# Second FFN of a two-layer transformer: moving the next tokens' scaling, the mixed units' turning and the router's top-4 steps to other units

## The chip, the cores and the metric

The kernel runs as one program on one core of a Trainium2 chip. The metric is device time in microseconds (us) for one launch. A core has five engines that work side by side, each with its own queue of instructions taken strictly in order: TensorE (PE, matmuls and transposes), VectorE (DVE), ScalarE (ACT), GpSimd (POOL) and SyncE (SP, which here only issues DMAs). They wait for each other through semaphores. PE's matmuls write to PSUM banks, which DVE and ACT read.

## The reference, cut to what matters

Two layers follow each other, each with a cross-attention and a feed-forward part (FFN). The change is in the FFN of the second layer, on 2048 tokens of width 256:

```python
probs = jax.nn.softmax(xt @ w_router, axis=-1)              # 128 experts
topk_p, topk_idx = jax.lax.top_k(probs, TOPK)               # TOPK = 4
topk_w = topk_p / (jnp.sum(topk_p, axis=-1, keepdims=True) + EPS)
gate = (xt @ w_gate).reshape(T, K, I)                       # K = 8 units of I = 128
up = (xt @ w_up).reshape(T, K, I)
basis = jax.nn.silu(gate) * up
mix_sel = mix[topk_idx]                                     # (T, 4, 8)
mixed = jnp.einsum('tek,tki->tei', mix_sel, basis)
down = jnp.einsum('tei,ih->teh', mixed, w_down)
out = jnp.einsum('teh,te->th', down, topk_w * expert_scale[topk_idx])
out = out + jax.nn.silu(xt @ shared_w_gate) * (xt @ shared_w_up) @ shared_w_down
```

Since `w_down` is the same for all experts, the kernel first adds up each token's eight units with weights that the router gives, and applies `w_down` once.

## The kernel before, in words

Everything is ordered by hand: each engine has its own function, which emits its instructions in a fixed order, and semaphore waits (`wait_ge`) tie the engines together. Products in high precision are done as three fp16 matmuls (high x high, high x low, low x high; the helper `product`, lines 311 to 313), so each fp32 operand exists as a high and a low half.

The second FFN works on four groups of 512 tokens (`c` = 0 to 3, `NG` = 4, `TG` = 4 tiles of 128 tokens each). The function `group1(c, following)`, which exists once for ACT, DVE and PE, goes through ten units (`u` = 0 to 9, `U1` = 10). A unit is on PE twelve matmuls of 512 columns: six into a gate bank (`pS`) and six into an up bank (`pP`). ACT then takes the silu of the gate bank (line 867, `gate1`), and DVE multiplies it with the up bank (line 1593, `hidden1`, which counts `m_h`). The banks are double: PE may start unit u when DVE has done `hidden1` of unit u - 2. Units 0 and 1 are the shared FFN; units 2 to 9 are two halves for each of the four token tiles, which DVE adds up with the router's weights (`mix1`, lines 1610 and 1613; `mixed_sum`, line 1621, every second unit).

Around the units lie the other steps of a group, each at a given unit:

- PE `transpose_mixed(c - 1)` (line 2276) turns the mixed sums of the group before, once DVE's last `mixed_sum` has counted `m_mixed`. ACT `mixed_hi` (line 871) and DVE `mixed_lo` (line 1627) make its two halves, and PE `down_mixed(c - 1)` multiplies with `w_down`; DVE `update1` (line 1632) adds the result to `x`.
- PE `transpose_tokens(c + 1)` (line 1897) turns the normalised tokens of the next group, after DVE `group_scales` (line 980) has written them. That step needs the reciprocal deviations, which POOL makes with Newton steps (semaphore `ln_ready`) from DVE's `group_stats` and `guess` at unit 0. ACT and DVE make the halves (`next_tokens_hi`, `next_tokens_lo`).
- Router of the next group: PE `router_logits`; DVE `router_max` (line 1561); ACT `router_exp` (line 884, between two table loads, since exp and silu are in different tables); DVE `router_top` (line 1567, top eight of 128) and `router_chosen` (lines 1579 and 1581, replacing the four chosen by match); PE `turn_weights` (line 2302), which waits for the semaphore `r_w`; ACT `weights_turned` (line 892); PE `mix_weights` (line 2308); DVE `router_mixture` (line 1585).
- PE `down_shared(c)` (products into `bV` and `bM`) needs the halves of units 0 and 1 and `update1` of the group before.

In the trace several tensors appear under the buffer that holds them: the mixed sums and their turned form are `parts`, hidden units are `e`, the second place of the mixed sums is `qq`, the router's exponentials and the chosen ones are `raw`, and normalised tokens are `gxn`.

Of the kernel before, what the change touches and what calls it, by code (L numbers as in the profile page):

```python
# [59 lines left out]
def flamingo_layers(nc, x_in, ctxT_in, gates_in, consts, w0, out):  # L60

    ctx = ExitStack()
    with ctx:
# [503 lines left out]
        def _(act):  # L567
# [295 lines left out]
            def gate1(c, u):  # L863
                act.wait_ge(s["m_g"], c * U1 + u + 1)

                act.wait_ge(s["m_h"], c * U1 + u + 1)
                act.activation(sg[:, u % 2, :], bS[u % 2][:, :], ACT.Silu, scale=1.0 / WS).then_inc(s["m_silu"], 1)  # L867

            def mixed_hi(c):
                act.wait_ge(s["m_mT"], c + 1)  # L870
                act.activation(mT[:, 0], bQ[:, :], ACT.Copy).then_inc(s["m_mhi"], 1)

            def shared_hi(c, u):
                act.wait_ge(s["m_h"], c * U1 + u + 3)

                act.activation(hT[:, u, 0, :], hh32[:, u % 2, :], ACT.Copy).then_inc(s["m_hi"], 1)

            def router_exp(c):
                act.wait_ge(s["r_e"], c + 1)
                if c:  # L880
                    act.wait_ge(s["r_w"], c)
                lgt = (bR if c else bM)[:, :].rearrange("p (t e) -> p t e", t=TG)
                for t in range(TG):
                    last = act.activation(rex[:, t, 0:E1], lgt[:, t, :], ACT.Exp, bias=nrm[:, t:t + 1], scale=1.0 / WS,
                                          accum_out=rsum[:, t:t + 1])
                last.then_inc(s["r_exp"], 1)

            def weights_turned(c):
                act.wait_ge(s["r_wT"], c + 1)
                if c:  # L890
                    act.wait_ge(s["r_c"], c)
                act.activation(WT[:, :], bR[:, :], ACT.Copy).then_inc(s["r_wTc"], 1)

            def next_tokens_hi(c):
                for k in range(KC):
                    act.wait_ge(s["fx_mm"], NG * KC + c * KC + k + 1)
                    act.activation(tokens_of(c)[:, 0, k], TOKENS_1[k][:, :], ACT.Copy).then_inc(s["fx_hi"], 1)

            def group1(c, following):
                for u in range(U1):  # L900
                    gate1(c, u)
                    if u == 0 and c:
                        mixed_hi(c - 1)
                        weights_turned(c)
                    if u in (1, 2):
                        shared_hi(c, u - 1)
                    if u == 2 and c == 0:
                        weights_turned(c)
                    if u == 4 and following:
                        next_tokens_hi(c + 1)  # L910
                    if u == 7 and following:
                        router_exp(c + 1)
# [8 lines left out]
        def _(dve):  # L921
# [8 lines left out]
            def step(ins):  # L930

                dve.wait_ge(s["dve_step"], mark(ins))
# [624 lines left out]
            def router_max(c):  # L1557

                lgt = (bR if c else bM)[:, :].rearrange("p (t e) -> p t e", t=TG)
                dve.wait_ge(s["r_logit"], c + 1)  # L1560
                step(dve.tensor_reduce(rmx[:, :], lgt, AX.X, ALU.max))
                dve.tensor_scalar(nrm[:, :], rmx[:, :], -1.0 / WS, None, ALU.mult).then_inc(s["r_e"], 1)

            def router_top(c):
                dve.wait_ge(s["r_exp"], c + 1)
                for t in range(TG):
                    last = dve.max(top8[:, t, :], rex[:, t, 0:E1])
                step(last)
                step(dve.tensor_reduce(tw[:, :], top8[:, :, 0:4], AX.X, ALU.add))
                step(dve.scalar_tensor_tensor(out=tw[:, :], in0=rsum[:, :], scalar=EPS1, in1=tw[:, :], op0=ALU.mult,  # L1570
                                              op1=ALU.add))
                dve.reciprocal(tw[:, :], tw[:, :])
                step(dve.memset(top8[:, :, 4:8], -1.0))
# [14 lines left out]
            def hidden1(c, u):  # L1588
                dve.wait_ge(s["m_silu"], c * U1 + u + 1)
                dve.wait_ge(s["m_u"], c * U1 + u + 1)  # L1590
                if u in (2, 3):
                    dve.wait_ge(s["m_lo"], c * 2 + u - 1)
                dve.scalar_tensor_tensor(out=hh32[:, u % 2, :], in0=[bPa, bPb][u % 2][:, :], scalar=HS / WS,  # L1593
                                         in1=sg[:, u % 2, :], op0=ALU.mult, op1=ALU.mult).then_inc(s["m_h"], 1)
# [53 lines left out]
            def group1(c, following):  # L1648
                for u in range(U1):
                    hidden1(c, u)  # L1650
                    if u in (1, 2):
                        shared_lo(c, u - 1)
                    if u == 0 and following:
                        dve.wait_ge(s["a_upd"], min((c + 2) * TG // NT, B - 2 if c == 0 else B))
                        group_stats(c + 1)
                        guess(grstd[:, :], gvar[:, :]).then_inc(s["ln_guess"], 1)
                    if u == 0 and c:
                        mixed_lo(c - 1)
                    if u == 1 and c == 0:
                        out_update(B - 1)  # L1660
                    if u == 2:
                        router_mixture(c)
                    if u == 3 and c:
                        update1(c - 1)
                    if u > 2 and u % 2 == 0:
                        mixed_sum(u - 1)
                    if u >= 2:
                        mix1(c, u)
                    if following:
                        if u == 3:  # L1670
                            dve.wait_ge(s["ln_ready"], LN_BATCHES + c + 1)
                            group_scales(c + 1)
                        if u == 5:
                            next_tokens_lo(c + 1)
                        if u == 6:
                            router_max(c + 1)
                        if u == 8:
                            router_top(c + 1)
                        if u == 9:
                            router_chosen(c + 1)  # L1680
                mixed_sum(U1 - 1)
                restart()
# [207 lines left out]
        def _(pe):  # L1890
# [357 lines left out]
            def router_logits(c):  # L2248
                pe.wait_ge(s["fx_lo"], NG * KC + c * KC + KC)
                for t in range(TG):  # L2250
                    for k in range(KC):
                        last = product(pe, (bR if c else bM)[:, t * E1:(t + 1) * E1], [tokens_of(c)[:, j, k, t * P:(t + 1) * P] for j in range(2)],
                                       [wr[j][:, k, :] for j in range(2)], k == 0, k == KC - 1)
                last.then_inc(s["r_logit"], 1)
# [17 lines left out]
            def transpose_mixed(c):  # L2272

                pe.wait_ge(s["m_mixed"], c + 1)
                for t in range(TG):
                    last = pe.transpose(bQ[:, t * P:(t + 1) * P], mixed[:, t, :], ident[:, :])
                last.then_inc(s["m_mT"], 1)
# [34 lines left out]
            def group1(c, following):  # L2312
                for u in range(U1):
                    unit(c, u)
                    if c == 0:
                        if u == 0:
                            out_product(B - 2)
                        if u == 2:
                            out_product(B - 1)
                            turn_weights(c)  # L2320
                        if u == 3:
                            mix_weights(c)
                    else:
                        if u == 0:
                            transpose_mixed(c - 1)
                            turn_weights(c)
                        if u == 1:
                            mix_weights(c)
                        if u == 2:
                            down_mixed(c - 1)  # L2330
                    if u == 4 and following:
                        pe.wait_ge(s["r_cc"], c + 1)
                        if c == 0:
                            pe.wait_ge(s["a_upd"], B)
                        transpose_tokens(c + 1, NG, TOKENS_1)
                    if u == 5:
                        down_shared(c)
                    if u == 6 and following:
                        router_logits(c + 1)

            for slot in range(-1, B):
                b = slot + 1
# [107 lines left out]
```

## Time and profile before

| | |
|---|---|
| median of 3 runs | 1164.63 us (1162.78 to 1167.25) |
| profiled execution | 1165.4 us, its span 1163.6 us |
| PE busy | 1015.1 us (87%) |
| DVE busy | 863.8 us (74%) |
| ACT busy | 606.9 us (52%) |
| POOL busy | 376.1 us (32%) |

The span is the time from the first to the last instruction of the profiled execution. Shares are means over stages with different limits: the second FFN is only the stretch from about 984 us to the end, and what bounds it must be read there. In rows of the timeline, the first number is the start in us from the span's start, the second the duration of the row; `xN` is how many instructions a row merges, and what stands in brackets is the engine's idle time just before and the instruction that ended it. The end of a matmul is modelled, so a matmul's duration is longer than the distance to the next start.

### The profile page before, as it was taken

To read this page: it belongs to the slowest core of one execution; us is meant where nothing else is said; L and a number is where in the kernel's file an instruction comes from. 1 tells how busy PE (TensorE), PEld (TensorE's weight loads), DVE (VectorE), ACT (ScalarE), POOL (GpSimd) and SP (SyncE) were. 2 spreads that over 40 slices of the span, in tenths; PEclk is the share of its full clock that TensorE was granted. 3 is DMA by queue.
4 is the path that set the end of the run, shared out by engine and by line. 5 is a ranking of instruction groups with operands and counts; after the bars stand their busy time and mean duration, and the time that the engine had idled before them with its cause. 6 is when DMAs were issued, how large, how long until landed. Compare 5 with 4: busy or idle time off the path is not lost.

```text
span 1163.6 us, 21550 instructions
## 1 busy us (share of the span) xinstructions
PE 1015.1 (87%) x7628; PEld 712.9 (61%) x7628; DVE 863.8 (74%) x2088; ACT 606.9 (52%) x1406; POOL 376.1 (32%) x672
## 2 busy tenths in 40 slices
PE   3777999999999999978459899999999778787987
PEld 2456878787878788867335565666655344444543
DVE  3668998989898988887734876675746777667555
ACT  2357878787878778878533433232334534233231
POOL 1547465655646374532100022031041432000000
PEclk9689999999999999999979999999999567899888
DMA  7145776565665657567633004003120300000000
GB/s 271 26 122 121 141 170 138 104 132 104 122 125 111 128 103 144 92 127 183 80 77 146 1 1 91 6 19 49 12 55 6 60 18 16 5 1 19 19 1 37
DMA packets 234640, 92.47 MB, mean 79 GB/s; under 512 B 193442, under 2 KB 227364, under 8 KB 233764
## 3 DMA queue, kind: packets, MB, share of 16 engines
q1 hardware_dynamic: 232084, 83.74, 34.5%
q10 hardware_dynamic: 2448, 7.35, 2.5%
q8 instruction: 61, 1.00, 0.4%
q14 instruction: 47, 0.39, 0.1%
HBM read 20.79 MB, written 2.10 MB: 20 GB/s over the span
## 4 chain that ended last, share of the span: by engine, by line
PE 58%; DVE 21%; ACT 8%; issue 7%; DMA 3%; POOL 1%; ACTq 1%; DVEq 0%; POOLq 0%
PE bV L1968 5%; PE pS L311 4%; PE pS L312 4%; PE pS L313 4%; PE pP L311 3%; PE pP L312 3%; PE pP L313 3%; PE bQ L1952 3%; DVE pk L1070 3%; PE bM L311 2%; PE bM L312 2%; PE bM L313 2%; ACT pk L631 2%; PE bR L311 2%; PE bR L313 2%
## 5 line engine op out<-in xcount | busy, mean ns | idle before, releaser
L631 ACT ACTIVATE pk<-p,einvp 128x192 f16<-128x192 f32 (+1 forms) x256 | 109.1, 496 | 74.9 <-DVE einvp L1049 74.9
L1968 PE MATMUL bV<-raw,va 128*128 128x256 f16 x832 | 103.8, 277 | 23.5 <-DMA raw<-pk 16.0
L782 ACT ACTIVATE e<-pS 128x512 f32<-128x512 f32 x64 | 38.1, 596 | 159.2 <-PE pS L313 159.2
L1743 POOL TENSOR_TENSOR qh<-qa,qh 128x512 f16<-128x512 f32 x64 | 74.1, 1158 | 129.6 <-ACT qh L603 129.5
L1070 DVE SCALAR_TENSOR_TENSOR pk<-p,einvp,pk 128x192 f16<-128x192 f32 (+1 forms) x256 | 106.7, 478 | 10.4 <-ACT pk L631 8.8
L1399 DVE SCALAR_TENSOR_TENSOR e<-pP,e 128x512 f32<-128x512 f32 x64 | 44.1, 690 | 89.7 <-PE pP L313 65.4
L1968 PEld LDWEIGHTS bV<-raw,va 128*128 128x128 f16 x832 | 82.0, 99 | 36.2 <-DMA raw<-pk 16.3
L311 PE MATMUL bQ<-xT,parts 128*128 128x256 f16 x244 | 69.8, 286 | 19.6 <-DVE rv L1023 12.1
L1747 POOL TENSOR_TENSOR qa<-qa,qs 128x512 f32<-128x512 f32 x64 | 81.2, 1269 | 0.3
L1952 PEld LDWEIGHTS bQ<-hsel,sq 128*128 128x128 f32 x488 | 62.6, 196 | 25.5 <-DVE qs L1041 22.2
L1952 PE MATMUL bQ<-hsel,sq 128*128 128x2 f32 x488 | 62.9, 251 | 11.9 <-DVE qs L1041 11.2
L311 PE MATMUL bM<-parts,oT 128*128 128x256 f16 x256 | 69.9, 273 | 3.9 <-DVE x L1083 3.9
L613 ACT ACTIVATE p<-pP,ebias,rq 128x320 f32<-128x320 f32 (+1 forms) x128 | 70.8, 556 | 0.8 <-DVE ebias L1061 0.7
L613 ACT ACTIVATE p<-pS,ebias,rq 128x320 f32<-128x320 f32 (+1 forms) x128 | 71.1, 557 | 0.1
L313 PE MATMUL bM<-parts,oT 128*128 128x256 f16 x256 | 70.0, 273 | 0.0
L312 PE MATMUL bM<-parts,oT 128*128 128x256 f16 x256 | 70.0, 273 | 0.0
L313 PE MATMUL bQ<-xT,parts 128*128 128x256 f16 x244 | 69.9, 287 | 0.0
L312 PE MATMUL bQ<-xT,parts 128*128 128x256 f16 x244 | 69.9, 287 | 0.0
L1593 DVE SCALAR_TENSOR_TENSOR e<-pP,e 128x512 f32<-128x512 f32 x40 | 27.5, 689 | 52.6 <-PE pP L313 41.7
L867 ACT ACTIVATE e<-pS 128x512 f32<-128x512 f32 x40 | 23.5, 597 | 80.7 <-PE pS L313 80.6
L1709 POOL TENSOR_TENSOR awork<-arstd 128x4 f32<-128x4 f32 x9 | 1.8, 200 | 189.9 <-DVE arstd L1018 189.5
L623 ACT ACTIVATE oT<-bV 128x512 f16<-128x512 f32 x64 | 38.0, 594 | 45.7 <-PE bV L1968 45.4
(564 smaller groups left out, 3339.7 us busy)
## 6 DMA issues: line engine op xcount, KB each, us to landing
raw<-qh SPq DMA_DIRECT2D x256, 64.0 KB, 2.1
va<-va SPq DMA_DIRECT2D x40, 128.0 KB, 2.9
va<-vC SPq DMA_DIRECT2D x24, 128.0 KB, 3.1
raw<-in_w_q SPq DMA_DIRECT2D x2, 1024.0 KB, 13.6
raw<-in_w_kv SPq DMA_DIRECT2D x2, 1024.0 KB, 13.8
raw<-in_w_o SPq DMA_DIRECT2D x1, 2048.0 KB, 8.3
raw<-in_w_g ACTq DMA_DIRECT2D x1, 2048.0 KB, 9.3
raw<-in_w_u ACTq DMA_DIRECT2D x1, 2048.0 KB, 8.4
```

The costliest lines, as they stand in the source:

```text
L311: pe.matmul(out_ap, lhsT[0], rhs[0], start=first, stop=False, skip_group_check=True)
L312: pe.matmul(out_ap, lhsT[0], rhs[1], start=False, stop=False, skip_group_check=True)
L313: return pe.matmul(out_ap, lhsT[1], rhs[0], start=False, stop=last, skip_group_check=True)
L613: last = act.activation(p[:, n % 2, hh, cols], PAIR_BANKS[n % 2][:, hh, cols], ACT.Exp, bias=ebias[:, n % 2, j:j + 1], scale=rq[:, (n // H ...
L631: last = act.activation(pk[:, n % 2, hh, HI_AT[t]:HI_AT[t] + SPAN[t]], p[:, n % 2, hh, AT[t]:AT[t] + SPAN[t]], ACT.Copy, scale=einvp[:, n ...
L782: act.activation(sg[:, u % 2, :], bS[u % 2][:, :], ACT.Silu, scale=1.0 / WS)\
L1070: last = dve.scalar_tensor_tensor(out=pk[:, n % 2, hh, lo:lo + SPAN[t]], in0=p[:, n % 2, hh, AT[t]:AT[t] + SPAN[t]], scalar=einvp[:, n % 2 ...
L1399: dve.scalar_tensor_tensor(out=hh32[:, u % 2, :], in0=[bPa, bPb][u % 2][:, :], scalar=HS / WS, in1=sg[:, u % 2, :], op0=ALU.mult, op1=ALU. ...
L1743: pool.tensor_tensor(qh[:, m % 2, 1], qa[:, m % 2], qh[:, m % 2, 0], ALU.subtract).then_inc(s["q_lo"], 1)
L1747: pool.tensor_tensor(qa[:, m % 2], qa[:, m % 2], qs[:, :, :], ALU.add).then_inc(s["q_add"], 1)
L1952: last = pe.matmul(q_bank(m)[:, 2 * t:2 * t + 2], sq[:, ab * L + t * P:ab * L + (t + 1) * P], hsel[:, :], start=(ab == 0), stop=(ab == 1), ...
L1968: last = pe.matmul(bV[:, t * 2 * P:(t + 1) * 2 * P], va[:, b % 2, of, cols], pT[:, r, :, turned, :], start=(k == 0), stop=(k == len(terms) ...
```

## The change: what it does

It moves steps between units of the same group and changes no instruction.

- DVE: `router_top` goes from unit 8 to 7 and `router_chosen` from 9 to 8; `group_scales` goes from unit 3 to 2; `mixed_lo` from unit 0 to 2; `update1` from unit 3 to 4.
- PE: `transpose_mixed` goes from before `turn_weights` at unit 0 to behind `mix_weights` at unit 1; `down_mixed` from unit 2 to 3; `down_shared` from unit 5 to 6, ahead of `router_logits`.
- ACT: `mixed_hi` goes from unit 0, ahead of `weights_turned`, to unit 1.

```diff
@@ ACT, group1
                     if u == 0 and c:
-                        mixed_hi(c - 1)
                         weights_turned(c)
                     if u in (1, 2):
                         shared_hi(c, u - 1)
+                    if u == 1 and c:
+                        mixed_hi(c - 1)
@@ DVE, group1
-                    if u == 0 and c:
+                    if u == 2 and c:
                         mixed_lo(c - 1)
...
-                    if u == 3 and c:
+                    if u == 4 and c:
                         update1(c - 1)
...
                     if following:
-                        if u == 3:
+                        if u == 2:
                             dve.wait_ge(s["ln_ready"], LN_BATCHES + c + 1)
                             group_scales(c + 1)
                         if u == 5:
                             next_tokens_lo(c + 1)
                         if u == 6:
                             router_max(c + 1)
+                        if u == 7:
+                            router_top(c + 1)
                         if u == 8:
-                            router_top(c + 1)
-                        if u == 9:
                             router_chosen(c + 1)
@@ PE, group1
                         if u == 0:
-                            transpose_mixed(c - 1)
                             turn_weights(c)
                         if u == 1:
                             mix_weights(c)
-                        if u == 2:
+                            transpose_mixed(c - 1)
+                        if u == 3:
                             down_mixed(c - 1)
...
-                    if u == 5:
+                    if u == 6:
                         down_shared(c)
-                    if u == 6 and following:
-                        router_logits(c + 1)
+                        if following:
+                            router_logits(c + 1)
```

Three places show how the queues change. The first is DVE's queue at the end of a group, units 8 and 9, up to the first hidden unit of the next group. `e<-pP,e` is `hidden1`, `parts<-parts,qq` is `mixed_sum`. Before (the first row is `router_top` of unit 8, the first `e<-pP,e` is unit 9):

```order
L1567 MAX top<-raw 128x8 x4
...
L1573 MEMSET top 128x4x4
L1593 SCALAR_TENSOR_TENSOR e<-pP,e 128x512
...
L1579 MATCH_REPLACE raw<-top,raw 128x132 x4
L1581 TENSOR_TENSOR raw<-raw 128x4x128
L1621 TENSOR_TENSOR parts<-parts,qq 128x128
L936 ISA
L1593 SCALAR_TENSOR_TENSOR e<-pP,e 128x512
```

After (the first row is `router_top` of unit 7, and the `e<-pP,e` rows are units 8, 9 and 0; line numbers are one higher):

```order
L1568 MAX top<-raw 128x8 x4
...
L1574 MEMSET top 128x4x4
L1594 SCALAR_TENSOR_TENSOR e<-pP,e 128x512
...
L1580 MATCH_REPLACE raw<-top,raw 128x132 x4
L1582 TENSOR_TENSOR raw<-raw 128x4x128
L1594 SCALAR_TENSOR_TENSOR e<-pP,e 128x512
...
L1622 TENSOR_TENSOR parts<-parts,qq 128x128
L937 ISA
L1594 SCALAR_TENSOR_TENSOR e<-pP,e 128x512
```

The five rows from `MAX` on now stand ahead of unit 8's hidden unit, and the replacement stands ahead of unit 9's.

The second place is PE's queue around unit 1 of a following group. Before, from the last matmul of unit 0 on; `bQ<-ident,parts` turns the mixed sums, `bR<-ident,raw` the router's choice:

```order
L313 MATMUL pP<-gxT,raw 128x512
L2276 MATMUL bQ<-ident,parts 128x128 x4
L2302 MATMUL bR<-ident,raw 128x128 x4
L311 MATMUL pS<-gxT,raw 128x512
...
L2308 MATMUL bR<-mixp,parts 128x8 x4
L311 MATMUL pS<-wbig,gxT 128x512
```

After:

```order
L313 MATMUL pP<-gxT,raw 128x512
L2303 MATMUL bR<-ident,raw 128x128 x4
L311 MATMUL pS<-gxT,raw 128x512
...
L2309 MATMUL bR<-mixp,parts 128x8 x4
L2277 MATMUL bQ<-ident,parts 128x128 x4
L311 MATMUL pS<-wbig,gxT 128x512
```

The turning of the mixed sums stands one unit and the product of the mix weights later.

The third place is DVE's queue at units 2 to 4 of a group with c > 0. Before, from `router_mixture` (`cc<-bR,tw`) at unit 2 to unit 4's hidden unit:

```order
L1585 TENSOR_TENSOR cc<-bR,tw 128x32
...
L1593 SCALAR_TENSOR_TENSOR e<-pP,e 128x512
L1632 SCALAR_TENSOR_TENSOR x<-bV,gscale,x 128x256 x2
L1632 SCALAR_TENSOR_TENSOR x<-bM,gscale,x 128x256 x2
...
L980 TENSOR_SCALAR gxn<-x,gmv,grstd 128x256 x4
L1593 SCALAR_TENSOR_TENSOR e<-pP,e 128x512
```

After, from `mixed_lo` (`parts<-bQ,parts`) at unit 2 to the update at unit 4:

```order
L1628 TENSOR_TENSOR parts<-bQ,parts 128x512
L1586 TENSOR_TENSOR cc<-bR,tw 128x32
...
L981 TENSOR_SCALAR gxn<-x,gmv,grstd 128x256 x4
L1594 SCALAR_TENSOR_TENSOR e<-pP,e 128x512
...
L1594 SCALAR_TENSOR_TENSOR e<-pP,e 128x512
L1633 SCALAR_TENSOR_TENSOR x<-bV,gscale,x 128x256 x2
L1633 SCALAR_TENSOR_TENSOR x<-bM,gscale,x 128x256 x2
```

The scaling now has one hidden unit, one unit's mixing and the update behind it instead of ahead of it, and `mixed_lo` has come in ahead of it.

## Rows read from the trace of the kernel before

**Rows 1.** Windows: length, busy us of each engine, PEclk (1.00 is 2.4 GHz).

```profile
700.00:890.00 190.00, 188.17 (x1287) 116.92 (x1286) 122.03 (x277) 58.70 (x103) 37.62 (x54) 1.00 0.21 36
984.00:1153.60 169.60, 147.34 (x791) 79.48 (x787) 107.36 (x347) 50.79 (x101) 7.98 (x36) 0.91 0.03 11
```

**Rows 2.** PE's waits from 985 us on: total us, times, longest us.

```profile
PE bQ L2276 <- DVE parts L1621: 13.1, 4, 3.7
PE bQ L1897 <- DVE gxn L980: 6.5, 3, 2.3
```

**Rows 3.** Timeline of PE, the tail's turning of the mixed sums.

```profile
1154.85 0.66 PE L2276 MATMUL bQ<-ident,parts 128*128 128x128 f32 x4 [2.36 <-DVE parts L1621]
```

**Rows 4.** Timeline of PE, from group 0's last unit into group 1's.

```profile
1030.90 0.38 PE L313 MATMUL pP<-raw 128*128 128x512 f16 x1
1034.78 1.11 PE L2276 MATMUL bQ<-ident,parts 128*128 128x128 f32 x4 [3.50 <-DVE parts L1621]
...
1036.55 0.63 PE L311 MATMUL pS<-raw 128*128 128x512 f16 x1
```

**Rows 5.** Timeline of PE, turning of the next tokens in group 1.

```profile
1049.29 0.38 PE L313 MATMUL pP<-wbig,raw 128*128 128x512 f16 x1
1051.92 0.63 PE L1897 MATMUL bQ<-ident,gxn 128*128 128x128 f32 x4 [2.25 <-DVE gxn L980]
...
1052.83 0.38 PE L311 MATMUL pS<-wbig,raw 128*128 128x512 f16 x1
```

**Rows 6.** Windows, each exactly one unit of PE; columns as in rows 1.

```profile
1025.94:1028.53 2.59, 2.59 (x14) 1.17 (x13) 0.92 (x3) 2.12 (x3) 0.00 (x0) 1.00 0.00 0
1009.93:1014.21 4.28, 4.28 (x15) 1.61 (x13) 0.67 (x3) 1.45 (x3) 0.00 (x0) 0.60 0.00 0
1036.55:1039.62 3.07, 3.07 (x13) 1.41 (x12) 1.40 (x8) 1.69 (x3) 1.50 (x8) 0.84 0.00 0
1077.98:1082.51 4.53, 4.53 (x13) 1.78 (x12) 1.41 (x8) 1.71 (x3) 2.39 (x12) 0.57 0.00 0
1095.87:1099.99 4.12, 4.12 (x13) 1.60 (x12) 0.51 (x2) 1.40 (x3) 0.00 (x0) 0.63 0.02 6
1122.33:1126.87 4.54, 4.54 (x14) 1.76 (x13) 0.69 (x1) 1.71 (x3) 0.00 (x0) 0.57 0.01 4
```

**Rows 7.** Timeline of DVE, units 7 to 9 of group 0 and unit 0 of group 1.

```profile
1025.14 0.35 DVE L1613 SCALAR_TENSOR_TENSOR qq<-e,cc,qq 128x128 f32<-128x128 f32 x1
1027.61 0.69 DVE L1593 SCALAR_TENSOR_TENSOR e<-pP,e 128x512 f32<-128x512 f32 x1 [2.12 <-ACT e L867]
...
1029.34 0.86 DVE L1567 MAX8 top<-raw 128x8 f32<-128x128 f32 x4
...
1030.87 0.69 DVE L1593 SCALAR_TENSOR_TENSOR e<-pP,e 128x512 f32<-128x512 f32 x1
...
1032.65 0.09 DVE L1579 MATCH_VALUE_LOAD raw<-top,raw 128x8 f32 x1
...
1033.83 0.69 DVE L1581 TENSOR_TENSOR raw<-raw 128x512 f32<-128x512 f32 x1
1034.44 0.28 DVE L1621 TENSOR_TENSOR parts<-parts,qq 128x128 f32<-128x128 f32 x1
```

**Rows 8.** Timeline of ACT, end of the router's exponentials and next silus.

```profile
1025.46 0.21 ACT L884 ACTIVATION_READ_ACCUMULATOR raw<-bR,nrm 128x1 f32 x1
...
1026.98 1.08 ACT L867 ACTIVATE e<-pS 128x512 f32<-128x512 f32 x2
```

**Rows 9.** Timeline of DVE, units 2 and 3 of group 0.

```profile
1004.51 0.19 DVE L1585 TENSOR_TENSOR cc<-bR,tw 128x32 f32<-128x32 f32 x1 [1.75 <-PE bR L2308]
...
1005.73 0.68 DVE L1593 SCALAR_TENSOR_TENSOR e<-pP,e 128x512 f32<-128x512 f32 x1
...
1007.51 1.38 DVE L980 TENSOR_SCALAR gxn<-x,gmv,grstd 128x256 f32<-128x256 f32 x4
```

**Rows 10.** PE's waits between 650 and 880 us, as in rows 2.

```profile
PE bV L311 <- DVE x L1460: 1.2, 3, 0.4
```

## The prediction, made before the change was run

> **What bounds the kernel now.** I read the page first: PE is busy 87% of the span, DVE 74%. That mean hides two stages, so I took windows. In the first layer's FFN PE is busy 188.2 of 190 us at a granted clock of 1.00; in the second FFN it is busy 147.3 of 169.6 us, DVE 107.4, ACT 50.8, and the clock granted to PE is 0.91 [rows 1]. PE bounds this stage too, but it is interrupted. Some 22 us are idle, and part of its busy time is slow.
>
> The waits of PE name the interruptions [rows 2]: four waits, 13.1 us together, of `transpose_mixed` (L2276) for DVE's last `mixed_sum` (L1621); three, 6.5 us together, of `transpose_tokens` (L1897) for `group_scales` (L980). Of the first four one, 2.36 us, is the tail [rows 3], where nothing but that chain is left; the change leaves it. So 10.7 + 6.5 = 17.2 us of idle time stand in the middle of the stage.
>
> Then the units right behind these waits. A full-speed unit takes 2.59 us at a clock of 1.00 (first row of rows 6). The unit 5 that follows the tokens' turning took 4.28 us in group 0 and 4.12 in group 2, and the unit 1 that follows the mixed sums' turning took 3.07, 4.53 and 4.54 us in groups 1 to 3; each with a granted clock of 0.57 to 0.84, that is, partly at 1.2 GHz instead of 2.4 [rows 6]. What PE did before the clock fell was to wait 2 to 3.7 us. In group 1 the tokens' wait of 2.25 us had no such sequel: eight transposes behind it took 1052.83 - 1051.92 = 0.91 us [rows 5], while the eight behind the wait of 3.50 us took 1036.55 - 1034.78 = 1.77 us [rows 4].
>
> **The end of a group, step by step** (times of group 0's end, rows 7 and 8; the other two following groups repeat it).
>
> Before, DVE did unit 8's hidden unit and mixing, then at 1029.34 `router_top` (1.53 us, to the next start at 1030.87), unit 9, and from 1032.65 `router_chosen` (1.79 us to the next start at 1034.44), and only then the last mixed sum [rows 7]. PE could have gone on at 1031.12 (last matmul at 1030.90, plus 2.59/12 = 0.22), and started at 1034.78 [rows 4]. It waited at `transpose_mixed`, the first thing in its queue.
>
> After, `router_top` stands at unit 7. DVE is through with unit 7's mixing at 1025.14 + 0.35 = 1025.49 and idles 2.12 us for ACT's silu of unit 8 [rows 7]. ACT's exponentials end at 1025.46 + 0.21 = 1025.67 [rows 8]; so `router_top` runs from about 1025.7 to 1027.24, inside that idle time, and unit 8's hidden unit starts at 1027.61 as before: slack 0.37 us. This is the step that frees time. It costs nothing as long as the silu is what unit 8 waits for; each tenth beyond 0.37 would go to PE, since unit 0 of the next group needs unit 8's result.
>
> `router_chosen` then starts at 1029.34 and its last result is out 1033.83 + 0.69 - 1032.65 = 1.87 us later, at 1031.21. PE's first wait is now for this one (`turn_weights`), at 1031.12: about 0.15 us with the signal. Unit 9's hidden unit starts at 1029.34 + 1.79 = 1031.13 (0.26 later than before) and ends at 1031.82; PE needs it for unit 1 after half of the eight transposes (0.45 us) at about 1031.7: 0.15 us more. The last mixed sum starts 1.78 us behind (1032.65 - 1030.87), at 1032.91 instead of 1034.44, and its reader is not due before unit 1 and the mix weights are through, past 1034.4. So 3.5 us of waiting become 0.3 us, in three groups: **new waits 0.9 us**.
>
> **What is late next.** `mixed_lo` is now behind unit 2's hidden unit and the second shared half. I price all three at the 0.69 us of a 512-column DVE step [rows 7]: 2.1 us after PE's end of unit 2, while `down_mixed` is due 2.59 us after it. Slack 0.5 us. Queued behind it are `router_mixture` and unit 2's mixing, 1005.73 - 1004.51 = 1.22 us, and the scaling, 1.38 us [rows 9]. `group_scales` so ends 2.1 + 1.22 + 1.38 = 4.7 us after unit 2; PE comes to `transpose_tokens` after units 3 and 4, 5.18 us, and `down_mixed` besides. The wait of 2.25 us goes. Unit 3's hidden unit, queued behind the scaling, ends at 4.7 + 0.7 = 5.4 us; unit 5 needs it after the turning, at 5.18 + 0.91 = 6.1 us or later. `update1` at unit 4 has until `down_shared`, two units on.
>
> Group 0 is different: `router_mixture` waits for the mix weights behind unit 3 [rows 9]. There the scaling would start at 1005.73 instead of 1007.51, 1.78 us earlier. Its wait was 6.5 - 2.3 - 2.25 = 1.95 us, so **0.2 us remain**. `router_logits` moves behind `down_shared` within the same gap and keeps its distance to unit 7, so the router's chain above starts as before. The store of a group waits for `update1`, a unit later; only the last store is at the end, and it doesn't move.
>
> **The sum**, against the profiled execution of 1165.4 us (its span 1163.6):
>
> - idle time removed: 17.2 us; and each of the six waits hides 0.16 us more, because the row before it is drawn to 1031.28 where the next matmul could start at 1031.12 [rows 4]: +1.0;
> - slow units: 4.28 + 3.07 + 4.53 + 4.12 + 4.54 - 5 x 2.59 = 7.6 us [rows 6];
> - slow transposes behind three of the waits: 3 x (1.77 - 0.91) = 2.6 us [rows 4, 5];
> - new waits: -0.9 - 0.2 = -1.1 us.
>
> That is 27.3 us: 1138.1 us, and since the profiled execution lies 0.8 us above the median of the runs, 1137.3 for the median. I say 1138.
>
> Whether the clock comes back is the term to be weighed. PE's waits of up to 0.4 us in the first FFN [rows 10] left the granted clock at 1.00 over 190 us [rows 1]; waits of 0.15 to 0.2 us should do no more. The ends of this term are 0 and 10.2 us; I take 10.2, as the new waits are nearest to rows 10. The Trainium skill (TensorE: Matmul & The Clock Gate, A second HAM failure mode: psum-queue depth-cycling) describes a kernel in which frequent micro-idles of PE between groups of matmuls made the clock swing between its two levels. By that rule this term would be 0, and the time 1148 us; no row of this trace has the clock fall after so short a wait.
>
> **Rivals.**
>
> *The clock falls all the same* (chance 0.12). The waits go, but the transposes and the two short waits at each group's start are enough for a fall to 1.2 GHz in each of the old five places. For it: a wait of 2 us was enough in two of three cases. Against it: rows 10 beside rows 1. It gives back 7.6 + 2.6 = 10.2 us: 1148 us.
>
> *The wait moves to DVE's queue* (0.11). `router_top` ahead of unit 8 is 0.37 us from holding up the hidden unit, and `router_chosen` now decides when PE goes on. If the exponentials come 2 us late against this queue, `turn_weights` waits 2 us in three groups, and the units behind turn slow as after the tokens' wait of group 2 (4.12 - 2.59 = 1.5 us, and 0.9 for the transposes): 3 x (2.0 + 1.5 + 0.9) = 13 us given back, 1151 us. Against it: ACT's part is counted from PE's unit 7, and the work between has not changed.
>
> *It does not do what it says* (0.04): DVE's queue as a whole, not its order, sets the pace; it would need DVE to be near busy, and it is at 107 of 170 us [rows 1]. Then 1160 to 1166 us.
>
> *Slower* (0.02): 22 us of idle time gone, PE runs dense for 150 us, and the chip grants it 1.2 GHz for a part of that. The waits and slow units return 27.3 us; a stretch at the low level costs as much again as its work takes at the high one, so it would need over 27.3 + 5.8 = 33 us of full-speed work at 1.2 GHz to come out slower, at 1171 us. Against it: 190 us of denser work at 1.00 [rows 1].
>
> **How the numbers follow.** The forecast has a chance of 0.71. Its own range is 1133 to 1142: the spread of the runs before (about 2 us either way) and 2 to 3 us for the clock of one place. To the upper side I take in the clock's rival and most of the queue's, up to 1151; to the lower 1132. What remains outside is about 0.15. A change of 0.5% is 5.8 us, about what a measurement of this kernel can tell from none: faster by more means below 1158.8. The first three cases lie there, but for a little of the third: 0.92. Within: 0.06. Slower: 0.02.
>
> **What would show it.** In the profile after: no wait of `transpose_mixed` but the tail's; none of `transpose_tokens` over 0.4 us; waits of `turn_weights` under 0.3 us in three groups; `router_top` starting within 0.1 us of the exponentials' end, ahead of unit 8; the granted clock of this stage near 1.00 behind the start of group 0 (whose first wait, 4 us, stays); and groups 1 and 2 of about 34 us each (ten units, 25.9; 36 matmuls of 256 columns and 24 of 128 by the spacing of a unit's, 3.9 and 1.3; sixteen transposes, 1.8; mix weights, by my estimate 0.8; waits 0.3). It is wrong if unit 0 of a group waits for unit 8's hidden unit, if `down_mixed` waits for `mixed_lo`, or if PE's clock is 0.5 to 0.9 behind the starts of groups 1 to 3.

## The result, and the profile after

| | before | changed | ratio, 95% interval |
|---|---|---|---|
| median, with the prediction | 1165.94 us (4 runs) | 1134.65 us (4 runs, 1131.08 to 1137.15) | 0.973 [0.969, 0.977] |
| the same kernels again, more rounds | 1163.57 us (11 runs) | 1134.38 us (5 runs, 1133.68 to 1135.45) | 0.975 [0.972, 0.978] |

The change makes the kernel faster by 29 us; 1138 was forecast. The page of the changed kernel's profile begins:

```profile
span 1129.3 us, 21550 instructions
...
PE 1002.4 (89%) x7628; PEld 706.8 (63%) x7628; DVE 863.3 (76%) x2088; ACT 607.2 (54%) x1406; POOL 378.2 (33%) x672
```

The work is the same (DVE, ACT and POOL are busy as before), but PE is busy 12.7 us less: its matmuls ran at 1.2 GHz for a shorter time. The windows of the two stages (columns as in [rows 1]; the second begins where PE starts group 0's unit 2 and ends 1.0 us behind the last matmul of the last unit):

```profile
700.00:890.00 190.00, 187.54 (x1285) 116.45 (x1283) 121.34 (x275) 57.43 (x101) 37.16 (x54) 1.00 0.21 34
987.19:1119.15 131.96, 130.63 (x752) 71.86 (x752) 99.07 (x313) 46.52 (x89) 9.17 (x36) 0.98 0.03 13
```

The second window of [rows 1] begins 10 us ahead of that unit and so takes in a wait of 4 us that stands there. The same stretch of the kernel before is this one:

```profile
994.18:1153.60 159.42, 141.11 (x752) 76.43 (x752) 98.89 (x314) 46.37 (x89) 7.98 (x36) 0.91 0.03 11
```

The first FFN is as it was. In the second, PE was busy 141.1 of 159.4 us at a granted clock of 0.91 and is now busy 130.6 of 132.0 us at 0.98: 17.0 us less of idle time and 10.5 us less of busy time for the same matmuls. From the end of group 0's slow unit 2 to the last unit the granted clock is 1.00:

```profile
992.27:1118.14 125.87, 125.55 (x741) 70.07 (x739) 95.04 (x299) 44.80 (x86) 6.98 (x27) 1.00 0.04 14
```

The table of PE's waits from 960 us on answers to [rows 2]:

```profile
PE pS L311 <- DVE e L1594: 4.0, 1, 4.0
PE bQ L2277 <- DVE parts L1622: 2.4, 1, 2.4
...
PE bQ L1898 <- DVE gxn L981: 0.2, 1, 0.2
```

Of 13.1 us for the mixed sums the 2.4 of the tail are left, of 6.5 us for the tokens 0.2. The wait of 4.0 us is that of group 0's unit 2, which the change does not touch. The rows left out are two waits ahead of it and one of 1.4 us in the tail, which both kernels have.

To compare stages and not whole spans I take a mark that both kernels have, the start of that unit 2. First the changed kernel's row, then that of before:

```profile
987.19 0.61 PE L311 MATMUL pS<-wbig,gxT 128*128 128x512 f16 x1 [3.96 <-DVE e L1594]
```

```profile
994.18 0.61 PE L311 MATMUL pS<-wbig,gxT 128*128 128x512 f16 x1 [3.95 <-DVE e L1593]
```

From there to the end of the span it was 1163.6 - 994.18 = 169.4 us and is 1129.3 - 987.19 = 142.1 us: **27.3 us less**. The other 7 us between the two spans lie ahead of the mark, where both kernels have the same instructions. The profile of the changed kernel run again has its mark at 991.29 (below); in the eleven profiles that share the instructions up to the mark, that of before among them, it lies between 985.1 and 994.2. That part varies from run to run. How much the stage behind it varies depends on the kernel: the two profiles of the changed kernel agree within 0.2 us there, but of the kernel before, with its long waits, there is one profile only, and the run with only the scaling (below) shows that the slow work behind the same waits can differ by over 2 us.

**The end of a group after.** DVE's rows for units 7 to 9 of group 0 and unit 0 of group 1 answer to [rows 7]:

```profile
1014.36 0.35 DVE L1614 SCALAR_TENSOR_TENSOR qq<-e,cc,qq 128x128 f32<-128x128 f32 x1
1014.92 0.87 DVE L1568 MAX8 top<-raw 128x8 f32<-128x128 f32 x4 [0.21 <-ACT raw L884]
...
1016.36 0.07 DVE L1574 MEMSET top<- 128x16 f32 x1
1016.89 0.69 DVE L1594 SCALAR_TENSOR_TENSOR e<-pP,e 128x512 f32<-128x512 f32 x1 [0.46 <-DVE top L1574]
...
1018.62 0.09 DVE L1580 MATCH_VALUE_LOAD raw<-top,raw 128x8 f32 x1
...
1019.80 0.69 DVE L1582 TENSOR_TENSOR raw<-raw 128x512 f32<-128x512 f32 x1
1020.41 0.68 DVE L1594 SCALAR_TENSOR_TENSOR e<-pP,e 128x512 f32<-128x512 f32 x1
...
1022.30 0.29 DVE L1622 TENSOR_TENSOR parts<-parts,qq 128x128 f32<-128x128 f32 x1
1022.51 0.69 DVE L1594 SCALAR_TENSOR_TENSOR e<-pP,e 128x512 f32<-128x512 f32 x1
```

and PE's answer to [rows 4]:

```profile
1020.12 0.38 PE L313 MATMUL pP<-raw 128*128 128x512 f16 x1
1020.54 0.66 PE L2303 MATMUL bR<-ident,raw 128*128 128x128 f32 x4
1021.15 0.39 PE L311 MATMUL pS<-raw 128*128 128x512 f16 x1
...
1023.75 0.95 PE L2309 MATMUL bR<-mixp,parts 128*128 128x8 f32 x8
1024.56 0.64 PE L2277 MATMUL bQ<-ident,parts 128*128 128x128 f32 x4
```

The top eight fill the idle time ahead of unit 8's silu, and 0.46 us of it are still left. The replacement's last result is out at 1019.80 + 0.69 = 1020.49, and PE goes on at 1020.54 instead of 1020.12 + 0.22 = 1020.34: a wait of 0.2 us. The transposes take 0.61 us to the next start instead of 0.44, as unit 1 waits 0.17 us for unit 9's hidden unit. When PE comes to the mixed sums, at 1024.56, they have been ready for 2 us. The windows of the three units 1 and of unit 5 of groups 0 and 2, which answer to the last five of [rows 6]:

```profile
1021.15:1023.75 2.60, 2.60 (x14) 1.28 (x14) 2.57 (x8) 1.70 (x3) 0.00 (x0) 1.00 0.00 0
1055.30:1057.90 2.60, 2.60 (x14) 1.28 (x13) 2.57 (x8) 1.69 (x3) 0.00 (x0) 1.00 0.00 0
1089.45:1092.05 2.60, 2.60 (x14) 1.28 (x14) 2.01 (x6) 1.70 (x3) 0.00 (x0) 1.00 0.00 0
1000.83:1003.42 2.59, 2.59 (x14) 1.18 (x12) 2.45 (x9) 1.45 (x3) 0.00 (x0) 1.00 0.00 0
1071.72:1074.31 2.59, 2.59 (x13) 1.18 (x12) 2.47 (x7) 0.60 (x1) 0.00 (x0) 1.00 0.49 187
```

Where they took 3.07 to 4.54 us, they take 2.6.

### The profile page after: what moved, and what is told of

Same layout as the page of the kernel before. It is cut to its first block, busy times and chain, and to the rows that moved or that the text cites. A ratio compares the mean times of both kernels' runs of the same rounds, so it can differ in the third digit from the quotient of the medians.

```text
span 1129.3 us, 21550 instructions
## 1 busy us (share of the span) xinstructions
PE 1002.4 (89%) x7628; PEld 706.8 (63%) x7628; DVE 863.3 (76%) x2088; ACT 607.2 (54%) x1406; POOL 378.2 (33%) x672
## 4 chain that ended last, share of the span: by engine, by line
PE 60%; DVE 21%; ACT 8%; issue 6%; DMA 2%; POOL 1%; ACTq 1%; DVEq 0%; POOLq 0%
PE bV L1969 5%; PE pS L311 4%; PE pS L312 4%; PE pS L313 4%; PE pP L311 4%; PE pP L312 4%; PE pP L313 4%; PE bQ L1953 3%; DVE pk L1071 3%; PE bM L311 2%; PE bM L313 2%; PE bM L312 2%; ACT pk L631 2%; PE bR L313 2%; PE bR L311 2%
## 5 line engine op out<-in xcount | busy, mean ns | idle before, releaser
L1744 POOL TENSOR_TENSOR qh<-qa,qh 128x512 f16<-128x512 f32 x64 | 74.1, 1158 | 130.7 <-ACT qh L603 130.6
L1400 DVE SCALAR_TENSOR_TENSOR e<-pP,e 128x512 f32<-128x512 f32 x64 | 44.1, 690 | 89.0 <-PE pP L313 65.2
L1041 DVE TENSOR_TENSOR qa<-bQ,cosAB 128x512 f32<-128x512 f32 x61 | 42.0, 688 | 25.4 <-ACT sq L597 25.3
```

Source lines behind the costliest of these rows:

```text
L1041: dve.tensor_tensor(qa[:, j], bank[:, :].rearrange("p (a n) -> p a n", a=2), cosAB[:, :, :], ALU.mult)
L1744: pool.tensor_tensor(qh[:, m % 2, 1], qa[:, m % 2], qh[:, m % 2, 0], ALU.subtract).then_inc(s["q_lo"], 1)
```

## The experiments

For each I give the median against the runs of before on the same chip, and the stage, which is the span less the mark, as above (before 169.4, changed 142.1). The stage comes from one profile each, so differences of 1 to 3 us can be the clock of that execution.

**Only the scaling** (from the kernel before).

```diff
-                        if u == 3:
+                        if u == 2:
                             dve.wait_ge(s["ln_ready"], LN_BATCHES + c + 1)
```

> Only the scaling of the next tokens moves from unit 3 to unit 2. Theory (each wait of PE costs its idle time, and the slow clock behind it besides): the three waits for the tokens fall from 6.5 us to about 0.2, and units 5 of groups 0 and 2 come back to 2.6 us (3.2 us together), so about 10 us less than before, some 1156 us; the three waits for the mixed sums stay at 3.5 us. Rival (DVE's queue as a whole sets the pace, so what is saved at one wait comes back at the next): the waits for the mixed sums grow to about 5.5 us and the time stays within 2 us of before.

Median 1147.24 us, before 1162.88: ratio 0.986 [0.984, 0.989]. Stage 1146.3 - 989.07 = 157.2 us, 12.2 less. The waits for the mixed sums are to the digit what they were, those for the tokens gone, so the rival falls:

```profile
PE bQ L2276 <- DVE parts L1621: 13.1, 4, 3.7
...
PE bQ L1897 <- DVE gxn L980: 0.2, 1, 0.2
```

The 2 us beyond the expectation are the clock: behind the same waits as before, the slow stretches were shorter in this run (group 3's unit 1 took 3.30 us instead of 4.54, and group 2's eight transposes 0.94 us instead of 1.76).

**Only the router's steps** (from the kernel before).

```diff
-                        if u == 8:
+                        if u == 7:
                             router_top(c + 1)
-                        if u == 9:
+                        if u == 8:
                             router_chosen(c + 1)
```

> Only the top eight and the replacement move one unit sooner on DVE; PE still turns the mixed sums first. Theory: the last mixed sum is out 1.5 us sooner, so each of the three waits falls from 3.5 to about 2.0 us (4.5 us less). How much of the slow clock behind them (7 us in three groups) goes with it is open: 0 if it falls after a wait of 2 us too. 4.5 to 11 us less than before, 1155 to 1161 us. Rival (the freed time is that of the order of the mixed sums): nothing changes.

Median 1154.93 us, before 1162.88: ratio 0.993 [0.991, 0.996]. Stage 163.2 us, 6.2 less. The first wait of the three:

```profile
1029.46 0.66 PE L2276 MATMUL bQ<-ident,parts 128*128 128x128 f32 x4 [2.14 <-DVE parts L1621]
```

3.50 us have become 2.14, in the other two groups as well. That is 4.3 us in all (3.50, 3.73 and 3.50 before). The router's part works alone, but only by what it brings the last mixed sum forward.

**Only the mixed sums** (the changed kernel with the router's steps and the scaling put back).

```diff
-                        if u == 2:
+                        if u == 3:
                             dve.wait_ge(s["ln_ready"], LN_BATCHES + c + 1)
...
-                        if u == 7:
+                        if u == 8:
                             router_top(c + 1)
-                        if u == 8:
+                        if u == 9:
                             router_chosen(c + 1)
```

> Only the mixed sums' turning, its halves, product and update move later; router and scaling stay as before. Theory: PE now waits for the replacement instead, which stands right ahead of the last mixed sum on DVE (0.2 us sooner), so the three waits stay at 3.3 us under another name and the time falls by 1 to 2 us at most, 1164 us. Rival (turning the mixed sums later is what removes the wait): 10 to 18 us less.

Median 1149.31 us, before 1162.88: ratio 0.991 [0.988, 0.994]. Stage 157.1 us, **12.3 less, where 1 to 2 were expected**. The waits of PE:

```profile
PE bR L2303 <- DVE raw L1582: 10.1, 3, 3.5
...
PE bQ L1898 <- DVE gxn L981: 1.9, 1, 1.9
```

The time lies in the rival's range (10 to 18 us), but not by its mechanism. What was expected of the group starts came: PE waits 10.1 us for the replacement instead of 10.7 for the mixed sums. But the waits for the tokens in groups 1 and 2 are gone, although the scaling stands at unit 3 as before. And behind two of the three long waits the clock did not fall; PE's rows at the starts of groups 1 and 2:

```profile
1029.56 1.12 PE L2303 MATMUL bR<-ident,raw 128*128 128x128 f32 x4 [3.29 <-DVE raw L1582]
1030.46 0.63 PE L311 MATMUL pS<-raw 128*128 128x512 f16 x1
...
1068.58 0.66 PE L2303 MATMUL bR<-ident,raw 128*128 128x128 f32 x4 [3.52 <-DVE raw L1582]
1069.07 0.38 PE L311 MATMUL pS<-gxT,raw 128*128 128x512 f16 x1
```

The longer wait, 3.52 us, is followed by matmuls of 0.38 us in the records, those of 2.4 GHz, the shorter by matmuls of 0.63 us, those of 1.2 GHz. The units 1 and the transposes of groups 2 and 3, which ran at full speed behind such waits, make up some 5 of the 12.3 us, and no wait that was taken away accounts for them.

**All but the scaling** (the changed kernel with the scaling at unit 3; the diff is the first of these, turned round).

> The change without its scaling part. Theory: the waits for the mixed sums and the slow units 1 behind them are gone (17 us), the three waits for the tokens of 2 to 2.4 us and some slow units 5 are back: 17 us less than before, about 1148 us, and together with the scaling alone it adds up to the whole. Rival (parts interact, with denser work the clock does not fall behind 2.3 us waits): 20 to 22 us less.

Median 1138.31 us, before 1162.88: ratio 0.980 [0.977, 0.983]. Stage 1135.1 - 988.93 = 146.2 us, 23.3 less. Only one wait for the tokens is back:

```profile
PE bQ L1898 <- DVE gxn L981: 2.0, 1, 2.0
```

It is group 0's. Three such waits and 17 us were expected; the gain is beyond the rival's 20 to 22 us, and not because the clock stayed up behind such waits, as the rival had it, but because two of them are gone. So within the whole change the scaling is worth 146.2 - 142.1 = 4.1 us, though it is worth 12 alone, some 2 us of that by the clock: parts of the change take the same waits away.

**Only the update** (from the kernel before), to find what in the mixed sums' part did that.

```diff
-                    if u == 3 and c:
+                    if u == 4 and c:
                         update1(c - 1)
```

> The kernel before, with only the update of x moved from unit 3 to unit 4 on DVE. The run with only the mixed sums moved lost the waits for the tokens in groups 1 and 2, although the scaling stood where it was. Theory: the update (1.57 us) and the second half of the mixed sums ahead of the scaling made those waits; moving the update alone takes 1.6 us off each of the two waits of 2.25 us, leaves 0.7, and brings unit 5 of group 2 back: 3 to 5 us less than before. Rival (it was the turning on PE): the waits stay at 2.25 us and nothing changes.

Median 1155.0 us, before 1163.64: ratio 0.993 [0.991, 0.996]. Stage 1148.7 - 985.09 = 163.6 us, 5.8 less. The tokens' turning in group 1:

```profile
1042.93 0.63 PE L1897 MATMUL bQ<-ident,gxn 128*128 128x128 f32 x4 [0.82 <-DVE gxn L980]
1043.40 0.60 PE L1897 MATMUL bR<-ident,gxn 128*128 128x128 f32 x4
```

2.25 us have become 0.82, and 0.82 in group 2 too. That is 2.9 us, and group 2's unit 5, no longer slow, gives 1.5 us; the rest is the clock behind the group starts, which fell for longer than before in group 1 and not at all in group 3. The update of x stood ahead of the scaling in DVE's queue and made most of those waits. The rest, I think, is `down_mixed`: a unit later, it keeps PE busy between unit 3 and the turning, and DVE has that much more time. This part wasn't tried alone.

**The replacement 1.4 and 2.8 us later** (the changed kernel with two, then four additions on DVE, each waited for, whose results nothing uses).

```diff
+            def pad():
+                step(dve.tensor_tensor(gxn[:, 0:2, :], gxn[:, 2:4, :], gxn[:, 2:4, :], ALU.add))
...
                         if u == 8:
+                            for _ in range(2):
+                                pad()
                             router_chosen(c + 1)
```

> The change with two additions of 512 columns on DVE (about 1.4 us, results not used) ahead of the replacement in the three following groups. Theory: the wait of turn_weights grows from 0.2 to about 1.6 us, the short one of unit 1 stays at 0.2, and the clock stays at 2.4 GHz, since it was seen to fall only behind waits of 2 us and more: the stage gets 4.2 us longer. Rival (the clock falls behind any wait over 1 us): 4.2 us and 1 to 3 us more per group, 7 to 13 us in all.

One run, 1136.49 us. Stage 1134.7 - 987.93 = 146.8 us, 4.7 more than the changed kernel (4.2 expected, 7 to 13 by the rival); the three waits are 1.50 us each, and no unit behind them is slow:

```profile
1023.04 0.66 PE L2308 MATMUL bR<-ident,raw 128*128 128x128 f32 x4 [1.50 <-DVE raw L1582]
```

```profile
1023.64:1026.24 2.60, 2.60 (x13) 1.28 (x13) 2.57 (x8) 1.69 (x3) 0.00 (x0) 1.00 0.00 0
```

> As the run before, with four additions (2.8 us): the wait becomes 3.0 us. Theory: the stage gets 8.4 us longer by the waits and 1.5 to 2.8 us more per group by the slow units behind them, 13 to 17 us in all. Rival (idle time alone costs, the slow units were something else, such as the turning of the mixed sums): 8.4 us.

One run, 1147.79 us. Stage 1146.0 - 992.20 = 153.8 us, 11.7 more than the changed kernel. The three waits grew by 2.9 us each, 8.7 in all (the record shows 2.95 us); of the remaining 3.0 us 2.7 are slow work behind two of them. The windows of the three units 1:

```profile
1029.64:1033.40 3.76, 3.76 (x13) 1.59 (x12) 3.62 (x16) 1.68 (x3) 0.00 (x0) 0.68 0.00 0
1067.86:1070.46 2.60, 2.60 (x13) 1.28 (x13) 2.56 (x8) 1.69 (x3) 0.00 (x0) 1.00 0.00 0
1105.22:1108.75 3.53, 3.53 (x14) 1.53 (x13) 1.70 (x6) 1.70 (x3) 0.00 (x0) 0.73 0.00 0
```

So the rival (8.4 us) fails, since idle time is not all that such a wait costs; but the theory fails too in that it took the clock to fall behind each of the three. The size expected (13 to 17) was too large.

**The top eight 1.4 us longer** (the changed kernel with the two additions behind `router_top` at unit 7).

> The change with the two additions (1.4 us) behind the top eight at unit 7, ahead of unit 8's hidden unit. Theory: 0.37 us of it is covered by the silu of unit 8; the rest, 1.0 us, shows first as a wait of unit 0 for unit 8's hidden unit (0.8 us or so), and everything behind it moves by the same: 3.1 us more in three groups, without a fall of the clock. Rival (the cover is larger, because DVE idles elsewhere before unit 9): under 1 us in all.

One run, 1135.12 us. Stage 1133.3 - 987.90 = 145.4 us, 3.3 more. Unit 0 waits in three groups, as expected:

```profile
1019.74 0.39 PE L311 MATMUL pS<-raw 128*128 128x512 f16 x1 [0.76 <-DVE e L1594]
```

So the cover of `router_top` is real and narrow: beyond it, DVE's time at unit 7 goes to PE about one to one (the two additions take 1.46 us in this trace; less the 0.46 us of cover that is 1.0 us in each of three groups).

**The changed kernel again.**

> The changed kernel again, unaltered. In the two profiles the stretch from group 0's unit 2 to the end is 27.3 us shorter, while the stretch before it, whose instructions are the same, is 7 us shorter. Theory (that stretch varies from run to run by some us): 1135 to 1140 us, 25 to 30 us below before, and the stretch before group 0's unit 2 anywhere from 987 to 994 us. Rival (the change shortens the earlier part too): 31 us or more below before.

The medians are in the first table: 29.2 us below before (by the interval, 26 to 32 us). Its span is 1133.6 us, and its mark:

```profile
991.29 0.61 PE L311 MATMUL pS<-wbig,gxT 128*128 128x512 f16 x1 [3.95 <-DVE e L1594]
```

The stage is 142.3 us, 0.2 us off the first profile of the same kernel, while the mark lies 4.1 us later. The rival (31 us or more) is not excluded by the interval, but nothing in the traces speaks for it.

**A better start of group 0** (on top of the change).

```diff
@@ ACT
-            out_integers(B - 1)
...
             router_exp(0)
+            out_integers(B - 1)
@@ DVE
             router_top(0)
-            router_chosen(0)
@@ DVE, group1
                     hidden1(c, u)
+                    if u == 0 and c == 0:
+                        router_chosen(0)
```

> The changed kernel, and group 0's start mended: ACT does the router's exponentials of group 0 ahead of the last attention's integers, and DVE does unit 0's hidden unit ahead of the replacement. By the rows of the changed kernel PE waits 3.9 us there and its next unit runs at 1.2 GHz (5.1 us instead of 2.6). Theory: the silu of unit 0 comes 1.3 us sooner, its hidden unit 2.9 us sooner, so the wait falls to about 1.1 us and the slow unit goes: 3 to 5.5 us less than the changed kernel. Rival (the table load is placed ahead of the integers and the silu still comes late, or the second products of the attention wait instead): within 1 us of the changed kernel.

Median 1130.35 us (6 runs, 1128.26 to 1133.02): 4.0 us below the changed kernel on the same chip and 0.972 [0.969, 0.974] of before, the fastest of all. The wait of 3.96 us at unit 2:

```profile
987.96 0.39 PE L311 MATMUL pS<-wbig,gxT 128*128 128x512 f16 x1 [1.20 <-DVE e L1593]
```

It is 1.20 us, and the unit behind it runs at full speed. A new wait of 0.45 us has come at unit 3, for unit 1's hidden unit, which is now late by the replacement.

## Why the prediction was right, step by step

**The top eight one unit sooner.** Right. Start 0.04 us after the exponentials' last read (1014.67 + 0.21 = 1014.88) and a cover of 0.46 us left, where 0.37 was worked out. The run with 1.4 us more there shows that the step was priced by the right limit: 3.3 us, 3.1 expected.

**The replacement and PE's new waits.** Right: 0.15 and 0.15 us forecast, 0.20 and 0.17 measured, in each of three groups; 0.2 us forecast for the tokens in group 0, 0.2 in the table of waits. A period from group 1's first transposes (1020.54) to group 2's, which start at 1054.69, is 34.15 us; about 34 was forecast.

**`mixed_lo` and the scaling in time.** Right: DVE's rows of group 1 and PE's of the tokens' turning:

```profile
1027.88 0.69 DVE L1594 SCALAR_TENSOR_TENSOR e<-pP,e 128x512 f32<-128x512 f32 x1 [1.34 <-PE pP L313]
...
1029.08 0.68 DVE L1628 TENSOR_TENSOR parts<-bQ,parts 128x512 f16<-128x512 f32 x1
...
1030.89 1.38 DVE L981 TENSOR_SCALAR gxn<-x,gmv,grstd 128x256 f32<-128x256 f32 x4
```

```profile
1034.11 0.60 PE L1898 MATMUL bQ<-ident,gxn 128*128 128x128 f32 x4
```

`mixed_lo` ends at 1029.76, and `down_mixed` starts at 1030.21: slack 0.45 us, 0.5 forecast. The scaling ends at 1032.27, 1.8 us before the turning.

**The sum.** 27.3 us forecast, 27.3 in the stage between the two profiles. The parts agree as well: 17.0 us less of idle time for 17.2 forecast, and 10.5 us less of busy time for 10.2 of slow work. That it fits to a tenth is in part because forecast and comparison rest on the same profile of before. Against the medians (31.3 and 29.2 us) the forecast is 2 to 4 us short. Between the two profiles, what is left (7 us) lies ahead of the mark, where the instructions are the same; the variation of up to 9 us there is more than enough for the 2 to 4 us of the medians too, but no run shows that they lie there, nor that they are chance alone.

**What was right by luck, or not said.** Two things. The 10.2 us for the clock were taken from one execution of before. The experiments show that a long wait doesn't always bring the clock down. Leaving out the tail, and the wait of 4 us at group 0's start, which all kernels but the last one have, each with a slow unit 2 behind it, the seven profiles with waits of PE from 1.95 to 3.73 us in this stage have 27 of them, and slow work followed 21. None of the nine waits from 0.76 to 1.50 us had such a sequel (three of 1.50, three of 0.76, two of 0.82, one of 1.20). In the profile of before five of six waits were followed by slow work. An execution of the same kernel with fewer falls has less to give back; the run with only the scaling shows it, with the same waits and 2 us less behind them. As to the rival in which the clock falls all the same: the changed kernel has seven waits of 0.17 to 0.2 us between 992.27 and 1118.14, and the granted clock of that whole stretch is 1.00. The swing of the clock by frequent micro-idles that the Trainium skill describes (TensorE: Matmul & The Clock Gate, A second HAM failure mode: psum-queue depth-cycling) does not show in this trace. Second, the part on the scaling worked out the new schedule as a whole and so gave the right time, but it gave the update's move no merit ("has until `down_shared`"). In groups 1 and 2 the mixed sums' part, that move in it, suffices without the scaling's; the scaling at unit 2 is needed for group 0 alone, 4.1 us.

## What to carry to other kernels

When two engines hand work back and forth in a fixed order, look for the step that stands ahead of the late one in its queue but has slack itself, and for idle time earlier in that queue that is long enough for it; here 1.5 us fit into 2.1 us of waiting for a silu. Work out the new order on every queue up to the next hand-over, and try the parts alone: two parts here take away the same wait, and one (router) gives only about a quarter of their joint gain without the other (mixed sums): 6.2 of 23.3 us. For small gains, compare the stage from a common mark instead of the span; in the changed kernel the stage agreed to 0.2 us where spans differed by 4. Where long waits are left, the clock behind them adds its own variation of some us to the stage.

## What the runs showed of the hardware

The clock granted to PE after a wait is not a function of that wait's length. In one kernel, the three equal waits of 2.95 us were followed by a clock of 0.68, 1.00 and 0.73 over the next unit; in another a wait of 3.52 us left it at the high level and one of 3.29 us did not. Between the mark and the last unit, waits of up to 1.50 us never brought it down. In the tail the matter is open. All twelve profiles have a wait of 2.36 or 2.37 us there, four transposes, and a wait of 1.41 or 1.42 us; the changed kernel's rows:

```profile
1120.50 0.66 PE L2277 MATMUL bQ<-ident,parts 128*128 128x128 f32 x4 [2.36 <-DVE parts L1622]
1122.58 0.39 PE L311 MATMUL bV<-raw,parts 128*128 128x256 f16 x1 [1.42 <-DVE parts L1628]
1122.76 0.42 PE L312 MATMUL bV<-raw,parts 128*128 128x256 f16 x1
```

The transposes ran at 2.4 GHz in eleven of the twelve, and the matmuls behind the second wait, from the second one on, at 1.2 GHz in all (0.42 us in the records, where those of 2.4 GHz have 0.27). Which of the two waits did that isn't shown: after a wait of 3.73 us in the run with only the scaling, the first slow matmul came 1.15 us after PE had gone on. In the middle of the stage, a wait of 2 to 4 us so costs its length and, on top, anything from nothing to 3 us (0.9 in the eight transposes and 2.1 in unit 1, at group 1's start of the run with only the update moved).
